# A fused conv block and small MLP on 8 cores: where two ScalarE passes and one transpose stand in the steady order

**Trace summary.** One profiled execution on the slowest core, in us unless ns is written; L12 is line 12 of the kernel. 1 busy time (PEld: TensorE's weight loads), 2 busy tenths in 40 slices (PEclk: granted clock), 3 DMA queues, 4 the chain that ended last, 5 costly groups with the idle time before them and its releaser, 6 DMA issues.

```text
span 162.4 us, 4071 instructions; the slowest of 8 cores (159.9 to 162.4 us)
## 1 busy us (share of the span) xinstructions
PE 145.4 (90%) x1281; PEld 88.6 (55%) x1281; DVE 138.3 (85%) x542; ACT 102.0 (63%) x214; POOL 116.4 (72%) x287
## 2 busy tenths in 40 slices
PE   7988879998789999999999999999899999987960
PEld 3344434444266665647666464766456566765730
DVE  0589657999999899798989989795999999599982
ACT  3049973667668777685877769587665454465730
POOL 8478822452816989697996969799687999995700
PEclk9999999999999999999999999999999999999995
DMA  4568745244270331526062412204050202002084
GB/s 142 128 222 238 154 113 139 60 113 84 93 160 15 61 104 34 134 113 160 26 180 94 144 34 113 62 40 131 4 163 2 117 0 115 0 4 115 35 341 192
DMA packets 6725, 16.96 MB, mean 104 GB/s; under 512 B 944, under 2 KB 2992, under 8 KB 6704
## 3 DMA queue, kind: packets, MB, share of 16 engines
q1 hardware_dynamic: 6560, 16.56, 34.6%
q10 hardware_dynamic: 144, 0.15, 0.3%
HBM read 7.13 MB, written 6.42 MB: 83 GB/s over the span
## 4 chain that ended last, share of the span: by engine, by line
PE 67%; ACT 10%; DVE 6%; DMA 5%; issue 5%; POOL 3%; SPq 1%; ACTq 0%; DVEq 0%; POOLq 0%
PE p L424 17%; PE pm L501 11%; PE p L501 8%; PE p L399 7%; PE pt L380 6%; PE ph L488 5%; ACT zt_sb L658 5%; PE p L448 4%; PE p L533 4%; DMA x_sb<-x_dram 3%; POOL z_sb L890 3%; DMA win<-win 2%; PE pt L547 2%; ACT win L672 2%; ACT yt_sb L735 1%
## 5 line engine op out<-in xcount | busy, mean ns | idle before, releaser
L876 POOL TENSOR_SCALAR o_sb<-o_sb,rs_sb 128x128 f32<-128x128 f32 x98 | 50.2, 526 | 0.2
L424 PE MATMUL p<-win,late_sb 128*32 128x448 f32 x336 | 34.3, 539 | 2.2 <-issue 1.2
L890 POOL TENSOR_SCALAR z_sb<-x_sb,rs_sb 128x128 f32<-128x128 f32 x60 | 33.9, 578 | 2.7 <-POOL rs_sb L864 2.7
L715 ACT ACTIVATE h_sb<-ph 123x512 f32<-123x512 f32 (+1 forms) x38 | 19.8, 521 | 11.5 <-PE ph L488 11.1
L860 POOL TENSOR_SCALAR rs_sb<-stats 128x14 f32<-128x14 f32 x19 | 4.6, 240 | 31.1 <-DVE rs_sb L1061 31.1
L1015 DVE BATCH_NORM_STATS2 stats<-x_sb 128x6 f32<-128x256 f32 x56 | 21.7, 416 | 5.8 <-DMA x_sb<-x_dram 5.8
L424 PEld LDWEIGHTS p<-win,late_sb 128*32 128x32 f32 x336 | 10.8, 109 | 21.4 <-issue 21.2
L1024 DVE BATCH_NORM_STATS2 stats<-o_sb 128x6 f32<-128x256 f32 x56 | 21.9, 416 | 0.1
L672 ACT ACTIVATE win<-p,bn_bias,bn_scale 64x448 f32<-64x448 f32 x28 | 20.2, 720 | 2.9 <-PE p L399 2.4
L695 ACT ACTIVATE z_sb<-x_sb,rs_sb 128x128 f32<-128x128 f32 x38 | 17.2, 490 | 6.6 <-POOL rs_sb L864 6.3
L501 PE MATMUL pm<-h_sb,late_sb 123*126 123x256 f32 (+1 forms) x108 | 21.3, 336 | 0.0
(11 more groups left out here) (108 smaller groups left out, 248.2 us busy)
## 6 DMA issues: line engine op xcount, KB each, us to landing
out_dram<-o_sb SPq DMA_DIRECT2D x14, 448.0 KB, 2.5
x_sb<-x_dram SPq DMA_DIRECT2D x13, 448.0 KB, 4.5
win<-win SPq DMA_DIRECT2D x24, 114.0 KB, 2.3
late_sb<-late_dram SPq DMA_DIRECT2D x1, 544.0 KB, 5.6
win<-win SPq DMA_DIRECT2D x4, 85.5 KB, 2.3
x_sb<-x_dram SPq DMA_DIRECT2D x1, 256.0 KB, 3.4
x_sb<-x_dram SPq DMA_DIRECT2D x1, 192.0 KB, 4.8
early_sb<-early_dram ACTq DMA_DIRECT2D x1, 145.0 KB, 3.5
```

Source lines behind the costliest of these rows:

```text
L424: last = nc.tensor.matmul(p2[32 * b:32 * b + 32, 0:NH].rearrange("p (k a) -> p k a", k=NK), v2_sb[:, h, dx + 1, HALF * o:HALF * o + HALF], ...
L876: last = nc.gpsimd.tensor_scalar(o_sb[:, v, j], o_sb[:, v, j], rs_sb[:, w, 2, NJ + j:NJ + j + 1], rs_sb[:, w, 1, NJ + j:NJ + j + 1], ALU.m ...
L890: last = nc.gpsimd.tensor_scalar(z_sb[:, v, j], x_sb[:, v, j], rs_sb[:, v, 0, j:j + 1], rs_sb[:, v, 1, j:j + 1], ALU.mult, ALU.add)
```

**Timings so far.**

- time: 164.14 us (163.79 to 166.13)
- profiled execution: 164.25 us, span of the slowest core 162.4 us
- TensorE (PE) busy: 145.4 us, 90%
- VectorE (DVE) busy: 138.3 us, 85%
- GpSimd (POOL) busy: 116.4 us, 72%
- ScalarE (ACT) busy: 102.0 us, 63%
- mean granted TensorE clock, by core: 0.987 to 0.996
- 67.0 to 76.5 us (9.5 us): PE 9.11, DVE 8.74, POOL 8.14, ACT 7.18 us busy

**Reference program.**

```python
x = x + conv_ref(_ln_c(x), ...)       # x: (32, 56, 56, 128) f32
t = to_tokens(x)
t = t + ffn_ref(_ln_t(t), Wa, ba, Ws, bs)

def conv_ref(x, ...):                 # 1x1, grouped 3x3, 1x1, batch norms folded
    h = relu(bn1(conv1x1(x, w1)))     # 128 -> 64
    h = relu(bn2(conv3x3(h, w2)))     # 32 groups
    h = bn3(conv1x1(h, w3))           # 64 -> 128
    return relu(h + x)

def ffn_ref(x, ...):                  # per token
    # nibbles decoded from x by argmax(x[base:base+16] > 0.5) -> x_ge (8 x 40)
    # two pipelines (add, sub) of three 40x40 layers, relu between
    # rounded results -> one-hots of 16, times 2, and a carry, added to x
```

**Change tried.** In the loop's middle range (steps 6, 7 and 9 to 15; `outputs` and `yt_out` have work from step 9 on) ScalarE does `roots` and `yt_out` directly behind `h2_out`, ahead of `h0_out` part 0 and `zt_out`. TensorE does `outputs` behind `layer1` part 0, and no longer ahead of `layer0` part 1.

```diff
@@ TensorE, steady steps
                         at(step - 8, GROUPS, layer0, 0)
                         at(step - 5, GROUPS, conv3)
-                        at(step - 9, GROUPS, outputs)
                         at(step - 8, GROUPS, layer0, 1)
                         at(step - 8, GROUPS, layer1, 0)
+                        at(step - 9, GROUPS, outputs)
                         at(step - 8, GROUPS, layer0, 2)
@@ ScalarE, steady steps
                         at(step - 2, GROUPS, normalise_act, 1)
                         at(step - 5, GROUPS, h2_out)
+                        at(step - 1, GROUPS + BEHIND, roots)
+                        at(step - 9, GROUPS, yt_out)
                         at(step - 8, GROUPS, h0_out, 0)
-                        at(step - 1, GROUPS + BEHIND, roots)
                         at(step - 2, GROUPS, zt_out)
-                        at(step - 9, GROUPS, yt_out)
                         at(step - 8, GROUPS, h0_out, 1)
```

**Effect.** Run time went down by 2.3%.

The changed kernel took 160.05 us (159.93 to 160.12), against 163.96 us for the kernel before, run beside it: a ratio of 0.977, interval 0.975 to 0.979, so 3.9 us less (3.5 to 4.1 by the interval).

The account below looks back on a forecast made before the run. The prediction took TensorE to set the step of 9.51 us, with VectorE close to taking over; seven steps at 0.55 us saved each made 3.9 us, so 160.3 us, range 159.4 to 161.9 us.

Parts of the forecast that it names:

- TensorE sets the pace, before and after: Steps 9 to 15: TensorE bounds the step, 9.51 us before and 8.91 us after, with VectorE close behind at 8.79 us.
- Layer 0's second part follows conv3 at once: On TensorE: the h0 pass it waits for ends at 75.45 us, before conv3 ends at 76.17 us.
- The transpose costs 0.09 us behind a running layer 1: On TensorE: the results' transpose, exposed for 0.30 us before, costs 0.09 us once it stands behind layer 1.
- 0.60 us saved a step: TensorE's step: 0.69 us between conv3 and layer 0's second part go, 0.09 us return; 0.39 us if only the pause goes.
- VectorE would take 0.05 us of it: VectorE, at 8.79 us a step without its root wait, may cost part of the gain: 0.55 us taken, not 0.60.
- 3.9 us in all: Whole kernel: seven steps in the new order at 0.55 us saved a step, giving 160.3 us.
- Root and copy delay nothing on ScalarE: Square root and results' copy fit into the 0.80 us ScalarE idles ahead of h0, so h0 isn't delayed.
- The feared case: Root holds ScalarE up where VectorE lags, h0 comes late, step about 9.5 us; time stays at 164.2 or reaches 165 us.

**Why the prediction was right, and where a term was off.**

**The main cause.** In each of seven steps TensorE stood still for 0.39 us ahead of the transpose of the MLP's results, waiting for ScalarE's copies, and the transpose then stood alone in the chain for 0.30 us. The change took both off: a step went from 9.51 to 9.01 us, 7 x 0.50 = 3.5 us, and the kernel from 163.96 to 160.05 us. Both parts are needed. With TensorE's part alone the kernel took 162.28 us (step 9.30 us), with ScalarE's part alone 162.72 us (step 9.31 us); the two savings of a step, 0.21 and 0.20 us, don't add up to 0.50, because each part by itself leaves TensorE a wait that the other removes. Of ScalarE's two moves it is the earlier copy of the results that counts; with the square root alone put back the steady step stayed at 9.01 us.

**TensorE sets the pace, before and after.** This was the prediction's base and it held: in the changed kernel the chain through the steady steps holds no piece but TensorE's, and TensorE is busy for 9.01 of 9.01 us by the profile.

**Layer 0's second part follows conv3 at once.** Right: it starts as conv3 ends, at 65.34 us in the trace of the changed kernel.

**The transpose costs 0.09 us behind a running layer 1.** Right: 0.09 us. The page "TensorE: Matmul & The Clock Gate" of the Trainium skill, section "Step-by-step: what each phase is for", says that the drain of one matmul overlaps the fill of the next. The trace agrees: 0.30 us for the transpose behind a pause, 0.09 us in a stream, though the profile's ends of matmuls are modelled.

**0.60 us saved a step.** Too high by 0.10 us. The prediction's sum took conv3's end to layer 0 as 0.69 us and gave back 0.09 for the transpose, and took everything else as unchanged. But layer 0's second part costs 0.36 us directly behind conv3, where behind the transpose it had cost 0.22; layer 0's third part costs 0.11 us where it had 0.15. So conv3's end to the end of layer 0's third part went from 1.93 us (0.40 + 0.30 + 0.22 + 0.86 + 0.15) to 1.42 us (0.36 + 0.86 + 0.09 + 0.11). The term that the sum lacked is the 0.14 us more for layer 0's second part. Its price directly behind conv3 stood in the trace of the kernel before, in step 8, where the same two matmuls of layer 0's first part follow conv3 (core 6; start us, us, what):

```profile
46.00 1.08 PE p L448 x16
47.09 0.38 PE ph L488 x2
```

**VectorE would take 0.05 us of it.** Wrong: it took none. TensorE never waited for it there, and the 0.10 us less is TensorE's own; that the allowance for VectorE covered half of it is luck. VectorE is closer to its limit than forecast, though. Without its wait its step was put at 9.51 - 0.72 = 8.79 us, and it was busy for 8.95 to 8.98 us of 9.01, where it had been for 8.74 of 9.50. Single instructions took longer than before (one of the small steps behind the root 0.33 us, before 0.17); why was not tried.

**3.9 us in all.** The total was met (160.3 us forecast, 160.05 measured, 3.9 us less), but in part by luck: seven steps at the forecast 0.55 us are 3.85, and at the measured 0.50 they are 3.5. On each core the affected stretch shortened by 3.5 to 3.7 us. The other 0.2 to 0.4 us of the timed runs lie outside it; the measured interval, 3.5 to 4.1 us, allows them to be nothing but variation. In the profiled pair the spans differ by 4.2 us, and what goes beyond the stretch is one transfer of window rows in code that didn't change, 3.66 us in one execution and 2.89 in the other. That it is the same in the timed runs is likely, not shown.

**Root and copy delay nothing on ScalarE.** Right: the first h0 pass still waits for TensorE, 0.55 us where it was 0.80. The feared case, ScalarE held up by a late root and the pause back in front of layer 0, did not occur. A rival reading of the gain, that VectorE profits from the earlier root, does not hold. With ScalarE's part alone the root comes as early as in the changed kernel, and the kernel took 162.72 us, where this reading asked for 160.0 to 160.5. With the root alone put back behind the first h0 pass, the kernel took 160.39 us, at the same ratio to the kernel before (0.977) and the same step of 9.01 us, though VectorE's waits came back only in part. And in the changed kernel the cores on which VectorE still waited 1.7 us for the root in the 48 us from 60 to 108 us have the same steps as the one on which it didn't.

**What to carry to other kernels.**

When the engine that sets the pace waits for a small result, look for work in its list that doesn't need that result and put it ahead; then look at what feeds the result, since the wait may only move to the next consumer or to the next producer in line. Count a wait removed from TensorE as the pause plus what the matmul behind it costs more than in a stream, and count the same for the matmuls that get new neighbours. An idle time that vanishes on another engine (here VectorE's 0.72 us a step) is no gain by itself: put that one move back before crediting it, and see that the idle time really comes back with it.

**What the runs showed of the hardware that I had not expected.**

A wait that TensorE hardly stands still for can cost several times its length. With TensorE's part alone, the copy that layer 1 waits for ended at 66.08 us, the matmuls ahead at 66.11, and layer 1 started at 66.14, after a pause of 0.03 us. Its four f32 matmuls then took 1.13 us, where they take 0.86 in a stream, because their first weight load started 0.27 us late, only once the copy had landed. The price doesn't need a pause at all. In the late steps of the kernel before, the copy ended at 123.53 + 0.26 = 123.79 us and the matmuls ahead at 123.84 us; TensorE had no pause by the profile, and layer 1 took 1.13 us all the same:

```profile
123.53 0.26 ACT L735 COPY yt_sb<-p 96x128 f32<-96x128 f32 x1 [1.16 <-PE p L533]
...
123.84 0.72 PEld L501 LDWEIGHTS p<-h_sb,late_sb 123*126 123x126 f32 x4 [0.24 <-ACT yt_sb L735]
...
123.84 1.13 PE L501 MATMUL p<-h_sb,late_sb 123*126 123x256 f32 x4
```

The page "TensorE: Matmul & The Clock Gate" of the Trainium skill, section "Step-by-step: what each phase is for", says that weight loads can be pulled ahead of matmuls that are under way; in the traces layer 1's first load was pulled ahead where no late copy stood before it, and was not behind this one.

Two bf16 matmuls of 256 columns took 0.36 us directly behind conv3's f32 matmuls, and 0.22 us behind a transpose that had been waiting. The weight loads' timeline of the changed kernel has 0.17 us of idle ahead of theirs in the first case; what holds that load was not tried.
